# Window layer: the patch copies of GpSimd moved to VectorE, and the last piece's store issued ahead of the third piece's reload

**Profiler page.** One profiled execution on the slowest core, in us unless ns is written; L12 is line 12 of the kernel. 1 busy time (PEld: TensorE's weight loads), 2 busy tenths in 40 slices (PEclk: granted clock), 3 DMA queues, 4 the chain that ended last, 5 costly groups with the idle time before them and its releaser, 6 DMA issues. The chain is left out here.

```text
span 2289.9 us, 30821 instructions; the slowest of 8 cores (2270.5 to 2289.9 us)
## 1 busy us (share of the span) xinstructions
PE 1821.5 (80%) x11638; PEld 1003.6 (44%) x11638; DVE 1749.8 (76%) x1329; ACT 1155.8 (50%) x1987; POOL 1296.5 (57%) x635
## 2 busy tenths in 40 slices
PE   7896436878877878878877875758578999989998
PEld 3332123444444444444444441224223333368886
DVE  1798437899999999999999993559356766345666
ACT  3575344565757566665757550200113666635554
POOL 0142228899999999999999991115000112234563
PEclk9898758999999999999999997879779999999999
DMA  2368984361816344361816307595900000000000
GB/s 61 90 219 241 257 178 102 80 199 42 224 48 147 123 104 157 73 203 42 224 48 163 103 10 230 164 193 89 75 0 1 2 2 2 1 1 4 8 8 11
DMA packets 126226, 224.86 MB, mean 98 GB/s; under 512 B 55400, under 2 KB 62176, under 8 KB 125760
## 3 DMA queue, kind: packets, MB, share of 16 engines
q1 hardware_dynamic: 126080, 222.90, 38.7%
HBM read 151.86 MB, written 71.00 MB: 97 GB/s over the span
## 5 line engine op out<-in xcount | busy, mean ns | idle before, releaser
L714 POOL TENSOR_TENSOR b_hid<-b_hid,b_c_row 128x1024 f32<-128x1024 f32 x240 | 565.6, 2362 | 66.6 <-ACT b_carry L767 45.2
L860 PE MATMUL b_p_op<-b_diag_b,b_dtx_t 128*128 128x128 f32 x3072 | 397.3, 283 | 165.8 <-DVE b_hid L821 157.6
L860 PEld LDWEIGHTS b_p_op<-b_diag_b,b_dtx_t 128*128 128x128 f32 x3072 | 362.5, 194 | 330.9 <-DVE b_hid L821 184.0
L704 POOL TENSOR_TENSOR b_inp<-ahead_room,b_b_row 128x1024 f32<-128x1024 f32 x192 | 453.8, 2363 | 9.7 <-DMA b_b_row<-row_scratch 9.7
L899 PE MATMUL b_p_y<-b_hid,kept_ident 64*64 64x512 f32 x3072 | 374.9, 599 | 7.8 <-POOL b_hid L714 6.9
L821 DVE TENSOR_TENSOR_SCAN b_hid<-b_decay,b_carry,b_p_op 128x1024 f32<-128x1024 f32 x144 | 336.0, 2333 | 3.1 <-PE b_p_op L860 1.6
L821 DVE TENSOR_TENSOR_SCAN b_hid<-b_p_op,b_carry,b_inp 128x1024 f32<-128x1024 f32 x144 | 336.4, 2336 | 0.0
L767 ACT ACTIVATE b_carry<-b_hid 128x1 f32<-128x1 f32 x384 | 76.7, 200 | 337.8 <-DVE b_hid L821 334.5
L1611 DVE TENSOR_REDUCE g_part_max<-g_p_x 128x1 f32<-128x1024 f32 x128 | 153.7, 1216 | 87.3 <-PE g_p_x L1722 87.3
L763 ACT ACTIVATE b_decay<-ahead_room,ahead_a_neg 128x1024 f32<-128x1024 f32 x192 | 218.1, 1136 | 0.0
L763 ACT ACTIVATE b_p_op<-ahead_room,ahead_a_neg 128x1024 f32<-128x1024 f32 x192 | 212.0, 1104 | 0.2 <-issue 0.2
(11 more groups left out here) (216 smaller groups left out, 2618.4 us busy)
## 6 DMA issues: line engine op xcount, KB each, us to landing
b_c_row<-row_scratch SPq DMA_DIRECT2D x80, 512.0 KB, 16.6
b_b_row<-row_scratch SPq DMA_DIRECT2D x64, 512.0 KB, 16.8
xs_scratch<-a_xs SPq DMA_DIRECT2D x16, 768.0 KB, 6.8
dt_scratch<-a_dt SPq DMA_DIRECT2D x16, 768.0 KB, 7.5
dtx_scratch<-a_dtx SPq DMA_DIRECT2D x16, 768.0 KB, 7.0
ahead_room<-dt_scratch SPq DMA_DIRECT2D x24, 512.0 KB, 3.6
ahead_room<-dtx_scratch SPq DMA_DIRECT2D x24, 512.0 KB, 4.1
ahead_room<-xs_scratch SPq DMA_DIRECT2D x24, 512.0 KB
```

The costliest lines, as they stand in the source:

```text
L704: pool.tensor_tensor(inp[:, turn % NI, :], dtx[:, g % 2, :], b_row[:, i, :], ALU.mult).then_inc(s["input_pool"], 1)
L714: pool.tensor_tensor(h, h, c_row[:, i, :], ALU.mult).then_inc(s["product_pool"], 1)
L860: mm = pe.matmul(p_op[:, u % NS, block_of(b)], dtx_t[:, g % 2, block_of(b)], diag_b[:, k, block_of(b)], start=True, stop=True)
```

**Starting point.**

| what | value |
|---|---|
| times of three runs | 2447.96, 2388.25, 2291.87 us |
| the profiled execution's own time | 2291.65 us |
| its span, slowest core (core 5) | 2289.9 us |
| spans of all cores | 2270.5 to 2289.9 us |
| busy, share of the span | PE 80%, DVE 76%, POOL 57%, ACT 50% |
| DVE busy, 1474 to 1512 us (cutting, first reloads) | 20.7 of 38 us |
| DVE busy, 1512 to 1624 us (windows) | 96.9 of 112 us |
| DVE busy, 1624 to 1658 us | 0.3 of 34 us |
| DVE busy, 1658 to 1675 us (folding of the third size) | 16.5 of 17 us |

**Task.**

```python
xc = conv1x1(x, w1, b1)                       # 192 -> 64 channels
for nw in (4, 8, 12):                         # windows per side
    s = 64 // nw;  k = s + 64 % nw            # step 16, 8, 5; side 16, 8, 9
    hi = arange(nw)[:, None] * s + arange(k)[None, :]
    patches = xc[:, :, hi][..., hi]
    u4 = patches.transpose(0, 1, 3, 5, 2, 4).reshape(-1, 64, k, k)
    a = se(conv1x1(u4, w2, b2)) + dwconv3x3(u4, wpos, bpos)
    p = a.reshape(4, 64, k, k, nw, nw).transpose(0, 1, 4, 2, 5, 3)
    folded = zeros(...).at[:, :, hidx, widx].add(p)
    out_list.append(folded / cnt)             # cnt: how many windows cover a pixel
out = conv1x1(concat(out_list, axis=1) + x, w3, b3)
```

**Modification.** GpSimd's four copies of 1296 elements go to VectorE, behind its copies of the small sizes; GpSimd cuts nothing. In the next block the sequence of SyncE for the four pieces was store 0, reload 0, store 1, reload 1, store 2, reload 2, store 3, reload 3; it is now store 0, reload 0, store 1, reload 1, store 2, store 3, reload 2, reload 3. Each piece's store has a semaphore of its own.

```diff
@@ mamba_output_and_cut
@@ gpsimd
             pool.wait_ge(s["padded"], 1)
-            pool.wait_ge(s["conv"], NT)
-            pool.sem_inc(s["pool_go"], 1)
-            cutting(lambda o, i: pool.tensor_scalar(o, i, 1.0, 0.0, ALU.mult, ALU.add), 2, range(5, SIDE[2]))
@@ vector
             for j in range(2):
                 cutting(dve.tensor_copy, j, range(SIDE[j]))
+            cutting(dve.tensor_copy, 2, range(5, SIDE[2]))
@@ windows_attend_and_fold
+        stored_piece = [s[f"st2_{q}"] for q in range(PIECES)]
@@ sync
-            for q in range(PIECES):
+            def store_piece(q):
                 hold(sp, s["sp_go"], s["att"], NG[0] + NG[1] + PIECE_G * (q + 1))
                 w0, w1 = q * PIECE_W, (q + 1) * PIECE_W
                 for h in range(2):
-                    sp.dma_start(two_halves(att_d, 2, h, w0, w1), u[2][64 * h:64 * h + 64, w0:w1, :]).then_inc(s["st2"], 16)
-                hold(sp, s["sp_go"], s["st2"], 32 * (q + 1))
+                    sp.dma_start(two_halves(att_d, 2, h, w0, w1), u[2][64 * h:64 * h + 64, w0:w1, :]
+                                 ).then_inc(stored_piece[q], 16)
+
+            def reload_piece(q):
+                hold(sp, s["sp_go"], stored_piece[q], 32)
                 by_rows = att_d[2].rearrange("(c a r) -> c a r", c=CB, a=AREA[2])[q * PIECE_C:(q + 1) * PIECE_C]
                 half = n2 * n2 // 2
                 for p in range(2):
                     to = parts[CB * p + q * PIECE_C:CB * p + (q + 1) * PIECE_C, 0:AREA[2] * half]
                     sp.dma_start(to.rearrange("c (a r) -> c a r", r=half), by_rows[:, :, p * half:(p + 1) * half]
                                  ).then_inc(s["flat2"], 16)
+
+            for q in range(PIECES):
+                store_piece(q)
+                if q == PIECES - 1:
+                    reload_piece(q - 1)
+                if q != PIECES - 2:
+                    reload_piece(q)
```

More of the change, by code:

```diff
@@ L954, in mamba_output_and_cut @@
                                         "mm", "out", "mm_c", "conv", "cut0", "cut1", "cut2",
-                                        "padded", "sp_go", "pool_go")}
+                                        "padded", "sp_go")}
         block = ctx.enter_context(nc.Block())
@@ L1132, in windows_attend_and_fold @@
             "dw", "total", "se1", "mean", "se2", "hidden", "se3", "gain", "mm_y", "mm", "scaled", "tapped", "att",
-            "st0", "st1", "st2", "flat0", "flat1", "flat2", "clear", "add0", "add1", "add2", "half", "x_upper", "x_lower",
+            "st0", "st1", "st2_0", "st2_1", "st2_2", "st2_3", "flat0", "flat1", "flat2", "clear", "add0", "add1", "add2", "half", "x_upper", "x_lower",
             "mm_first", "first", "mm_x", "out", "sp_go", "pe_go")}
+        stored_piece = [s[f"st2_{q}"] for q in range(PIECES)]
         block = ctx.enter_context(nc.Block())
```

**After the run.** Run time stayed within half a per cent, down by 0.41%.

The changed kernel runs at 0.9959 of the time before (95% interval 0.9939 to 0.9979): 9 us less of 2286, between 5 and 14. Its median over 8 runs is 2277.5 us. Runs in which the cores of one half of the chip were slower, at a lower granted clock, are left out of the ratios; the profile of the new order alone is such a run on cores 0 to 3, so its stage times are those of cores 4 to 7, and only the count of the pairs takes all its cores.

The account below looks back on a forecast made before the run. The kernel was taken as a chain of stages with barriers, with two waits for transfers in the second layer. Gains of 7 and 7 us, 14 off a 2292 us run, gave 2278 us, range 2266 to 2291.

Parts of the forecast that it names:

- the cutting of the patches: Second layer's cutting: without GpSimd's copies VectorE ends earlier, so first store and first reduction come sooner; gain 7 us.
- the order of the transfers: End of the second layer's attention: last store ahead of the third reload, VectorE's wait 27 us instead of 34; gain 7 us.
- the 6.5 of the sum: VectorE's 16 small copies in the cutting: near 0.4 us each without GpSimd, 6.5 us instead of 14.1.
- as scaled: Four long copies moved to VectorE: 1.3 us each, scaled by size from its other copies, 5.3 us together.
- The order of the last store: End of attention: store goes out at once, 7 us sooner, then 17 us for the store and 10 for the reload.
- the first half of the forecast's way to a slower kernel: Cutting: small copies are slow by their stride, not GpSimd, so VectorE ends 5 us later; both halves give about 2301 us.
- Its second half: End of attention: the third reload, now later, collides with the last and costs 4 us more; both halves give about 2301 us.

**Why the prediction came out as it did.**

**The time and the main cause.** 2278 us were forecast and the median was 2277.5, but that is luck. The forecast was counted from one run of 2292 us, where the undisturbed runs of the kernel before have a median of 2286, and its gain of 14 us, 7 for the cutting of the patches and 7 for the order of the transfers, was too large: 9 us, or 0.41%, were measured, nearly all of it from the cutting. The main cause of the gain is that GpSimd no longer copies at the same time as VectorE. With the move of the copies alone the kernel ran at 0.9961 of the time before, with both parts at 0.9959. With GpSimd's copies kept, but started behind VectorE's, the stretch from the first copy to the first reduction was 21.7 us, against 31.7 before and 22.3 with the change.

**The cutting: mechanism right, term too small.** Forecast was that the small copies are long only beside GpSimd, that VectorE ends earlier with four copies more, and that all transfers of the stretch move up by 7 us. They moved up by 9.4. The sixteen small copies took 4.9 us up to the first store's issue, not the 6.5 of the sum, since they take 0.36 us and overlap a little; the large ones took 1.33 as scaled. The Trainium skill says in "Trainium Architecture — The Big Picture", section "What this means for kernel authors", that VectorE and GpSimd share one pair of ports to SBUF under an exclusive lock. The trace agrees: beside GpSimd's four copies of 2.66 us, four of VectorE's sixteen small ones took 2.71 us and the other twelve 0.36 to 0.37, which makes the 9.4 us.

**The order of the last store: the step that failed.** The forecast said that the store, issued 7 us sooner, would take its 17 us and the last reload its 10, so that VectorE's wait before the folding of 34 us becomes 27. The store did go out at once, 5 to 7 us sooner than before and 4 us sooner than with the copies alone moved. But the wait was 30.6 us, from 33.5, and on top of the moved copies, which alone gave 31.2, the order was worth nothing: 169.0 us from the first copy to the folding without it, 169.1 with it. Durations read in one order were carried to another. From the last store's issue to the last reload's passed 18.2 us and not 17, and the reload took 12.3 and not 10, beside the third one: of the 3.6 us that the wait is too long, about 1.3 lie on the store and 2.3 on the reload.

**Where it went.** The store's packets were slow. While both cores of a pair (0 and 1, 2 and 3, and so on) store, a 324-byte packet takes 101 ns in the changed kernel, and 63 while the partner reloads. Before, the pair took turns: of 114 slices of 2 us in which a core stored, its partner stored too in none. With two stores in a row on each core it did in 38 of 126. A view by windows shows it: from:to and length in us, busy time of PE, PEld, DVE, ACT and POOL, granted clock, DMA share, GB/s. First core 0 of the kernel before storing beside a reloading core 1, then cores 0 and 1 of the changed kernel, both storing:

```profile
1611.00:1615.00 4.00, 3.11 (x10) 1.44 (x8) 4.00 (x8) 0.00 (x0) 0.00 (x0) 1.00 1.33 117
```

```profile
1612.00:1616.00 4.00, 0.70 (x2) 0.50 (x2) 3.42 (x6) 0.00 (x0) 0.00 (x0) 0.79 1.35 53
...
1612.00:1616.00 4.00, 4.00 (x9) 1.73 (x8) 0.00 (x0) 2.06 (x4) 0.00 (x0) 0.80 1.40 51
```

The DMA share is the same 1.3 to 1.4, and the bytes are fewer than half. With the third store written in few large packets (a kernel for its time alone, as the values land in another order) both cores stored small packets in no slice of 88, the last reload followed the last store by 12.4 us in place of 18.2, and the wait was 25.4 us. That run also took 2304 small packets out of the core's own queue, so its 5.3 us are not the partner's alone. Keeping a core's own transfers apart did not help: with the two stores apart the wait was 36.9 us, with the third reload behind the last store 35.9, with all of them one at a time 35.2, and packets of 140 ns and more stayed. That a partner's stores slow a store rests on two things. In the count over ten kernels a packet takes 98 ns when both store and 62 when the partner reloads, no other pairing shows it (63 to 69 ns), and a shift of the two cores' times by 8 us takes it away (62 ns). And in one execution, where cores 4 and 5 happened to begin the layer within 0.1 us of each other, the packets of their second store, the only one of its core in flight, took 68 and 95 ns, and 31 to 60 on the other six cores. No run held one core of a pair back on purpose, so how much of the lost 7 us this explains is an inference and not measured. The Trainium skill's "HBM Reference", section "Specifications (TRN2)", says that the two cores of a domain share its bandwidth. The trace agrees that the pair is the unit, but 53 and 51 GB/s are far below the 358 a core that the page gives, and core 0 moved 117 beside a reloading partner; what the pair shares that makes small writes slow, no run shows.

**Rivals that fell.** A fixed rate of small packets for all that moves behind the last attended group: with the third reload in large packets, 2592 fewer (for its time alone, as the values land in another order), the wait was 29.2 us and not 22. Two stores of one core slowing each other: with them apart the slow stretch stayed. And the first half of the forecast's way to a slower kernel, copies slow by their stride: they took 0.36 us. Its second half, that the last and the third reload collide, came true in part: the last one took 12.3 us for the forecast's 10.

**Open.** Why the wait fell by 2 us with the moved copies alone; whether a pair takes turns only because its cores begin the layer some 8 us apart, half the distance between two stores, or whether the slow stores themselves push them apart; and why the packets took only 84 ns with everything one at a time while both stored.

**What to carry to other kernels.**

An engine that lengthens another's instructions is found by the spread of one shape's durations: twelve copies of 0.36 us and four of 2.71, as long and as many as the neighbour's, said it before any run. Put the neighbour's work behind, or on the first engine, and count nearly its whole length as given back, here 9.4 of 10.5 us. When a transfer is reordered, its duration belongs to what ran beside it, on the paired core too: look at both cores' timelines before carrying a duration over, and where a pair's stores and reloads alternate, expect that a new order may lose it.

**What was not expected of the hardware.**

- Packets of 324 bytes that a core stores take 1.6 times as long when the other core of the same pair stores too as when it reloads (98 ns to 62 over ten kernels, up to 201 in single slices). With the partner doing neither they took 41 ns, so its reloads seem to cost something too; how much is open, as 117 of those 275 slices, against 48 of the 551 beside a reload, are ones at 31 ns or less, mostly the first of a store.
- Issuing the store sooner made the run of all transfers hardly shorter: 5 to 7 us of earlier issue gave 3 us against the kernel before, and 4 us gave none against the one with the copies moved.
- GpSimd lost almost nothing to the sharing (2.66 us for 2.50), VectorE nearly the whole of GpSimd's time.
